# Keys, slots of scores and slots of carried keys by head, on 64 columns of TensorE's array each

**Profiler page.** How to read it: one execution, slowest core, us unless ns; L and a number is a source line. 1 busy time by engine, 2 the same in 40 slices (tenths; PEclk the granted TensorE clock), 3 DMA queues, 4 the chain that set the end, 5 groups by cost and what they waited for, 6 DMA issues and landing times.

```text
span 1310.5 us, 21956 instructions
## 1 busy us (share of the span) xinstructions
PE 1301.9 (99%) x8644; PEld 1150.5 (88%) x8644; DVE 934.2 (71%) x1887; ACT 534.5 (41%) x1551; POOL 426.4 (33%) x390
## 2 busy tenths in 40 slices
PE   9999999999999999999999999999999999999998
PEld 7888888888988888888888888888888898988886
DVE  6777777777777777777777677777777777767654
ACT  5634443344334443444334434444334434632221
POOL 4412342154223431234225422343123413442211
PEclk9999999999999999999999999999999999999999
DMA  7002100010000100010001000010000110000000
GB/s 239 27 33 82 33 17 2 1 57 17 1 1 25 33 17 2 25 33 17 1 1 55 8 13 2 25 33 18 1 25 25 65 34 1 1 1 33 33 33 33
DMA packets 20023, 36.04 MB, mean 28 GB/s; under 512 B 3024, under 2 KB 3024, under 8 KB 19920
## 3 DMA queue, kind: packets, MB, share of 16 engines
q1 hardware_dynamic: 19920, 34.63, 8.1%
HBM read 30.43 MB, written 4.19 MB: 26 GB/s over the span
## 4 chain that ended last, share of the span: by engine, by line
PE 99%; DVE 1%; issue 0%; ACT 0%; POOL 0%; POOLq 0%; DVEq 0%
PE p L1059 15%; PE p L1060 15%; PE p L1061 15%; PE t L1144 5%; PE o L1328 3%; PE s L1212 3%; PE xb L1281 3%; PE p L1212 2%; PE o L1264 2%; PE t L1328 2%; PE o L1266 2%; PE s L1155 2%; PE s L1636 2%; PE s L1156 2%; PE s L1157 2%; PE s L1637 2%
## 5 line engine op out<-in xcount | busy, mean ns | idle before, releaser
L1059 PE MATMUL p<-wvg_hi,xt_hi 128*128 128x512 f32 x508 | 201.5, 397 | 0.0
L1060 PE MATMUL p<-wvg_lo,xt_hi 128*128 128x512 f32 x508 | 198.5, 391 | 0.0
L1061 PE MATMUL p<-wvg_hi,xt_lo 128*128 128x512 f32 x508 | 197.9, 390 | 0.0
L554 POOL TENSOR_TENSOR orstd<-ovar,minus_half 128x8 f32<-128x8 f32 x32 | 52.4, 1637 | 424.8 <-DVE ovar L1010 424.8
L516 POOL TENSOR_TENSOR s_lo<-sums,s_hi 128x512 fp32r<-128x512 f32 x64 | 83.0, 1298 | 225.9 <-ACT s_hi L645 225.9
L1059 PE MATMUL p<-xt_hi,wsqk_hi 128*128 128x512 f32 x376 | 149.4, 397 | 0.0
L1060 PE MATMUL p<-xt_lo,wsqk_hi 128*128 128x512 f32 x376 | 146.9, 391 | 0.0
L1061 PE MATMUL p<-xt_hi,wsqk_lo 128*128 128x512 f32 x376 | 146.6, 390 | 0.0
L620 ACT ACTIVATE v_tok<-p 128x256 f32<-128x256 f32 x128 | 49.6, 387 | 220.8 <-PE p L1061 217.8
L908 DVE COPY hv<-xb 64x128 f32<-64x128 f32 x192 | 55.1, 287 | 89.4 <-PE xb L1281 88.1
L1061 PEld LDWEIGHTS p<-wvg_hi,xt_lo 128*128 128x128 f32 x508 | 95.4, 188 | 20.7
(11 more groups left out here) (284 smaller groups left out, 3549.9 us busy)
## 6 DMA issues: line engine op xcount, KB each, us to landing
raw<-in_Wvg SPq DMA_DIRECT2D x32, 256.0 KB, 2.7
raw<-in_Wsqk SPq DMA_DIRECT2D x24, 256.0 KB, 2.7
raw<-in_L_attn_Wo SPq DMA_DIRECT2D x16, 256.0 KB, 2.9
acc<-in_x SPq DMA_DIRECT2D x4, 1024.0 KB, 5.7
out<-acc SPq DMA_DIRECT2D x16, 256.0 KB, 2.0
acc<-in_x_turned SPq DMA_DIRECT2D x3, 1024.0 KB, 8.8
acc<-in_x_turned SPq DMA_DIRECT2D x4, 256.0 KB, 4.1
v_raw<-in_L_ffn_V SPq DMA_DIRECT2D x1, 1024.0 KB, 5.5
```

What stands on the lines that cost most here:

```text
L554: nc.gpsimd.tensor_tensor(orstd[:], ovar[:], minus_half[:], ALU.pow).then_inc(orstd_done, 1)
L1059: nc.tensor.matmul(out_, lh, rh, start=(k == 0), stop=False)
L1060: nc.tensor.matmul(out_, lh, rl, start=False, stop=False)
L1061: last = nc.tensor.matmul(out_, ll, rh, start=False, stop=(k == n - 1))
```

**Starting point.**

| | before |
|---|---|
| time, median of 3 | 1312.45 us |
| the profiled execution: its time, its span | 1312.18 us, 1310.5 us |
| TensorE (PE) busy | 1301.9 us, 99%, 8644 matmuls |
| VectorE (DVE) busy | 934.2 us, 71% |
| ScalarE (ACT) busy | 534.5 us, 41% |
| GpSimd (POOL) busy | 426.4 us, 33% |
| granted TensorE clock | full in every slice |

**Reference program.**

```python
z = cumlogsumexp(s)                      # over tokens, by slot
p = exp(s - z);  g = exp(z_before - z)
hk = hk * g[None, :] + k[:, None] * p[None, :]
ok = q @ hk                              # 64 slots per token and head
pv = softmax(ok)
hv = hv * g[:, None] + p[:, None] * v[None, :]
o = pv @ hv
```

**Modification.** Running keys, scores times slots, and carried keys times queries are done head by head, each with weights of 64 columns, the two heads at the two halves of the output partitions. The first result now stands with slots on partitions. It is scaled there by `rz_t` and then turned to tokens on partitions, and maximum, subtraction and exponential are done on that; the turn of `1/z` and its copy on ScalarE go. The exponential is turned back unscaled, and `1/z` is multiplied in from the bank on VectorE, where a ScalarE copy stood. The three kinds of products stand in one stretch, after the turns of the block before. VectorE's and ScalarE's orders around them are changed accordingly, and GpSimd's `sums_low` of half 0 moves behind two of the values.

```diff
@@ -343,7 +342,7 @@
         SB = [bank("s0"), bank("s1")]
         OB = bank("o")
         XB = bank("xb")
-        E_BANK, K_BANK, RZ_BANK, Y_BANK, PZ_BANK = TB[0], SB[1], TB[0], (TB[1], TB[0]), TB[1]
+        E_BANK, K_BANK, OK_BANK, Y_BANK, PZ_BANK = TB[0], SB[1], SB[1], (TB[1], TB[0]), TB[1]
@@ -657,6 +655,8 @@
             act.wait_ge(k_turned, cell.count(1, 1))
             nc.scalar.activation(k_tok[:].rearrange("p c n -> p (c n)"), K_BANK[:, 0:(CH - 1) * P],
                                  ACT.Copy).then_inc(k_tok_done, 1)
+            act.wait_ge(e_tok_done, cell.count(1, 1))
+            slots_high(act)
...
             values_scalar(act, cell, 1)
-            act.wait_ge(rz_turned, cell.count(1, 1))
-            nc.scalar.activation(rz_tok[:].rearrange("p c n -> p (c n)"), RZ_BANK[:], ACT.Copy).then_inc(rz_tok_done, 1)
-
             if not first(cell):
                 y_high(act, cell, 0)
                 y_high(act, cell, 1)
-                sums_high(act, cell, 0)
-                act.wait_ge(ok_summed, cell.count(1, 1))
-                slots_high(act)
-                values_high(act, cell, 0)
+            values_high(act, cell, 0)
             values_high(act, cell, 1)
             if not first(cell):
+                sums_high(act, cell, 0)
                 sums_high(act, cell, 1)
...
-            act.wait_ge(pz_turned, cell.count(1, 1))
-            nc.scalar.activation(pz_t[:], PZ_BANK[:], ACT.Copy).then_inc(pz_t_done, 1)
...
@@ -912,32 +899,30 @@
                 kept(dve, cell, c, hk_summed, hk_kept, hk[:, c, :], XB[:, 0:P], own[:])
 
             gate_vector(dve, cell, 0)
+            gate_vector(dve, cell, 1)
             keep_keys(0)
-            gate_vector(dve, cell, 1)
             keep_keys(1)
             if not first(cell):
                 y_low(dve, cell, 0)
-                y_sums(dve, cell, 0, meanwhile=lambda: keep_keys(2))
+            keep_keys(2)
+            if not first(cell):
                 y_low(dve, cell, 1)
-            else:
-                keep_keys(2)
-
-            flat = ok[:].rearrange("p c h m -> p (c h m)")
+
             groups = ok[:].rearrange("p c h m -> p (c h) m")
             if first(cell):
...
             dve.wait_ge(ok_summed, cell.count(1, 1))
-            dve.wait_ge(rz_tok_done, cell.count(1, 1))
-            nc.vector.tensor_tensor(flat, OB[:], rz_tok[:].rearrange("p c n -> p (c n)"),
-                                    ALU.mult).then_inc(ok_scaled, 1)
+            dve.wait_ge(rz_done, cell.count(1, 1))
+            nc.vector.tensor_tensor(okt[:], OB[:], rz_t[:], ALU.mult).then_inc(ok_scaled, 1)
             if not first(cell):
                 add_m24(dve, cell, 0)
-            dve.wait_ge(ok_scaled, cell.count(1, 1))
-            nc.vector.tensor_reduce(top[:], groups, AX_X, ALU.max).then_inc(top_done, 1)
-            if not first(cell):
+                y_sums(dve, cell, 0)
                 y_sums(dve, cell, 1)
+            dve.wait_ge(ok_turned, cell.count(1, 1))
+            by_token = OK_BANK[:].rearrange("p (g m) -> p g m", m=M)
+            nc.vector.tensor_reduce(top[:], by_token, AX_X, ALU.max).then_inc(top_done, 1)
             dve.wait_ge(top_done, cell.count(1, 1))
-            nc.vector.tensor_tensor(groups, groups,
+            nc.vector.tensor_tensor(groups, by_token,
                                     top[:].rearrange("p (g a) -> p g a", a=1).broadcast_to([P, 2 * CH, M]),
                                     ALU.subtract).then_inc(ok_less_top, 1)
...
-            nc.vector.tensor_tensor(pz[:].rearrange("p c h m -> p (c h m)"), flat,
-                                    rz_tok[:].rearrange("p c n -> p (c n)"), ALU.mult).then_inc(pz_done, 1)
...
                 add_u3(dve, cell)
+            dve.wait_ge(pz_turned, cell.count(1, 1))
+            nc.vector.tensor_tensor(pz_t[:], PZ_BANK[:], rz_t[:], ALU.mult).then_inc(pz_t_done, 1)
...
@@ -1235,39 +1221,48 @@
 
                 if c > 0:
                     pe.wait_ge(hk_kept, cell.count(CH - 1, c))
-                nc.tensor.matmul(XB[:, 0:P], k_tok[:, c, :], e_tok[:, c, 1:3, :].rearrange("p h m -> p (h m)"),
-                                 start=(c == 0), stop=True, skip_group_check=True).then_inc(hk_summed, 1)
+                elif first(cell):
+                    pe.wait_ge(xb_zeroed, 1)
+                for h in range(2):
+                    mm = nc.tensor.matmul(XB[h * DK:(h + 1) * DK, h * M:(h + 1) * M], k_tok[:, c, h * DK:(h + 1) * DK],
+                                          e_tok[:, c, 1 + h, :], start=(c == 0), stop=True, skip_group_check=True)
+                mm.then_inc(hk_summed, 1)
+
+            def slots_of_scores(c):
+                for h in range(2):
+                    nc.tensor.matmul(OB[h * M:(h + 1) * M, tokens(c)], e_tok[:, c, 1 + h, :], ws_t[:, c, h, :],
+                                     start=(c == 0), stop=True, skip_group_check=True)
+
+            def slots_of_carried(c):
+                pe.wait_ge(hk_kept, cell.count(CH - 1, c))
+                for h in range(2):
+                    mm = nc.tensor.matmul(OB[h * M:(h + 1) * M, tokens(c)], hk[:, c - 1, h * M:(h + 1) * M],
+                                          q_t[:, tokens(c)], start=False, stop=True, skip_group_check=True)
+                return mm
 
             token_proj(pe, cell, 0)
             token_proj(pe, cell, 1)
             pe.wait_ge(e_tok_done, cell.count(1, 1))
             pe.wait_ge(k_tok_done, cell.count(1, 1))
-            running_keys(0)
-
-            pe.wait_ge(rz_done, cell.count(1, 1))
-            turned(RZ_BANK, [rz_t[:, tokens(c)] for c in range(CH)], rz_turned)
             if not first(cell):
                 turned_y(pe, cell, 0)
+                turned_y(pe, cell, 1)
+            running_keys(0)
+            pe.wait_ge(scores_masked, cell.count(2, 2))
+            slots_of_scores(0)
+            slots_of_scores(1)
             running_keys(1)
-
-            pe.wait_ge(scores_masked, cell.count(2, 2))
-            for c in range(CH):
-                if c == 2 and not first(cell):
-                    pe.wait_ge(rz_tok_done, cell.count(1, 1))
-                    turned_y(pe, cell, 1)
-                if c == 2:
-                    running_keys(2)
-                o = OB[:, c * P:(c + 1) * P]
-                if c > 0:
-                    pe.wait_ge(hk_kept, cell.count(CH - 1, c))
-                    nc.tensor.matmul(o, q_t[:, tokens(c)], hk[:, c - 1, :], start=True, stop=False)
-                nc.tensor.matmul(o.rearrange("p (h m) -> p h m", h=2), ws_t[:, c, 0, :], e_tok[:, c, 1:4:2, :],
-                                 start=(c == 0), stop=False)
-                mm = nc.tensor.matmul(o.rearrange("p (h m) -> p h m", h=2), ws_t[:, c, 1, :], e_tok[:, c, 0:3:2, :],
-                                      start=False, stop=True)
+            slots_of_scores(2)
+            slots_of_scores(3)
+            running_keys(2)
+            slots_of_carried(1)
+            slots_of_carried(2)
+            mm = slots_of_carried(3)
             mm.then_inc(ok_summed, 1)
             if not first(cell):
                 rows_first(pe, cell)
+            pe.wait_ge(ok_scaled, cell.count(1, 1))
+            turned(OK_BANK, [okt[:, tokens(c)] for c in range(CH)], ok_turned)
...
-            pe.wait_ge(pz_done, cell.count(1, 1))
-            turned(PZ_BANK, [pz[:, c, :, :].rearrange("p h m -> p (h m)") for c in range(CH)], pz_turned)
+            pe.wait_ge(exp_done, cell.count(1, 1))
+            turned(PZ_BANK, [ok[:, c, :, :].rearrange("p h m -> p (h m)") for c in range(CH)], pz_turned)
```

More of the change, by code:

```diff
@@ L297, in attention @@
         k_tok = sb("k_tok", [P, CH - 1, P])
-        rz_tok = sb("rz_tok", [P, CH, P])
+        okt = sb("okt", [P, T])
         hk = sb("hk", [P, CH - 1, P])
         ok = sb("ok", [P, CH, 2, M])
-        pz = sb("pz", [P, CH, 2, M])
+        rz_t = sb("rz_t", [P, T])
         v_tok = sb("v_tok", [P, CH, VW])
@@ L325, in attention @@
         pz_t = sb("pz_t", [P, T])
-        rz_t = sb("rz_t", [P, T])
-        sb("rest", [P, CH * DV])
+        sb("rest", [P, 2 * CH * DV])
         ws_t = sb("ws_t", [P, CH, 2, P])
@@ L372, in attention @@
         own_done = sem("own_done")
+        xb_zeroed = sem("xb_zeroed")
         gn_half = sem("gn_half")
@@ L377, in attention @@
         s_proj, q_proj, k_proj, vg_proj = sem("s_proj"), sem("q_proj"), sem("k_proj"), sem("vg_proj")
-        e_turned, k_turned, rz_turned = sem("e_turned"), sem("k_turned"), sem("rz_turned")
+        e_turned, k_turned, ok_turned = sem("e_turned"), sem("k_turned"), sem("ok_turned")
         y_turned, pz_turned = sem("y_turned"), sem("pz_turned")
@@ L386, in attention @@
             sem("q_done"), sem("k_done"), sem("v_done"), sem("th_done"), sem("gate_done"))
-        e_tok_done, k_tok_done, rz_tok_done = sem("e_tok_done"), sem("k_tok_done"), sem("rz_tok_done")
+        e_tok_done, k_tok_done = sem("e_tok_done"), sem("k_tok_done")
```

(18 more changed lines are left out.)

**Predicted.** The prediction took TensorE to bound the kernel, at 99% of the chain of waits. Per cell 1.2 - 0.4 - 0.3 = 0.5 us, 16 us in 32 cells, gave 1297 us, range 1282 to 1314.

**Effect.** Run time stayed within half a per cent, down by 0.21%.

The changed kernel takes 1309.81 us (median of 16 runs, 1309.34 to 1310.46), the kernel before 1312.59 us in the same comparison (16 runs, 1312.28 to 1313.11): ratio 0.9979, 95% interval 0.9971 to 0.9986. It is faster by 2.8 us, or 0.2%; 16 us were forecast. The time is inside the forecast range, but that range reached up to 1314 us, above the kernel before; the gain is about a sixth of the forecast.

The account below looks back on a forecast made before the run.

Parts of the forecast that it names:

- The later sums and exponential keep slack: After the stretch: row products (over 2 us) hide the 0.69 us scaling, and sums and exponential, though later, delay nothing.
- TensorE bounds; gaps elsewhere are free: Whole kernel: TensorE is 99% of the chain of waits, so only its own sequence counts.
- Half-array pairs by columns run side by side: Keys, scores and carried products: column pairs expected to overlap like row pairs, eight products in 0.89 us.
- Gross gain 1.2 us a cell: Changed stretch: 14 full products, 3.1 us, become ten half-array pairs, 1.9 us.
- 0.4 us a cell for the switch to half-array products and back: Entering and leaving half-array work: first group after each switch takes 1.09 and 1.13 us instead of 0.89.
- 0.3 for the running keys: Keys' chain: each step waits for a product to drain, about 0.3 us, and VectorE's mask, 0.29; 0.3 us allowed.
- The subtraction ahead of the third mask: On VectorE: a 0.56 us subtraction now stands before the keys' third mask, with less TensorE work as cover.
- Four turns of `1/z` go, four of the scaled result come: TensorE's turns in each cell: removed and added ones cancel, 0.44 us against 0.44.
- 32 equal cells: Whole kernel: the net gain of 0.5 us counted once per cell, 32 times, 16 us.

**Why the prediction was wrong.**

The main cause of the measured outcome: the faster products and the turn of the scaled result left TensorE, which bounds the kernel, 0.39 us less a cell, and 0.21 of that was taken again by a wait that the change made itself. TensorE's second row products (the sums times Wo) stood until GpSimd had the low parts of the sums, which VectorE now adds up later. With only VectorE's four sums of half 0 moved ahead of the scaling of the first result, the changed kernel took 1301.3 us instead of 1309.8: 8.5 us, three times the change's own gain of 2.8 us. Of the 13 us that the forecast had too much, the wait is about half.

- **"The later sums and exponential keep slack."** This is the step that failed. The exponential did keep slack, the sums did not. Those of half 0 were moved behind the scaling of the first result on VectorE; then follow a copy on ScalarE and 1.3 us for each half on GpSimd, where the two halves now come one behind the other, and the second row products wait for both. There was hardly any slack to begin with: in the kernel before GpSimd ended the second half at 632.71 us and TensorE took it at 632.82 (median of the cells 0.10 us; when TensorE waits for it, the distance is 0.05). The change moved the sums back and TensorE's use of them forward. Each cell lost 0.21 us against before (the gap 0.35 to 0.53, the products 1.50 to 1.53); taking the wait away gave 0.27, as 0.06 of it had been there before. The prediction asserted the slack without a row, and followed no chain over the two other engines.
- **TensorE bounds; gaps elsewhere are free.** TensorE's busy share stayed at 99%, but what the prediction drew from it, that only TensorE's own sequence counts, did not hold: its share of the chain of waits fell from 99% to 95%, and moving four sums on VectorE changed the time by 8.5 us. What ScalarE's dropped copies (534.5 to 490.2 us busy) are worth was not tested by itself.
- **Half-array pairs by columns run side by side.** Right: four such products with 128 columns streamed take 0.44 us, with 7 ns between the starts in a pair, and with the same products on the whole array the changed kernel took 1328.9 us, 19 us more. The Trainium skill has matmuls on different tiles of the array, by rows or by columns, run at the same time ("TensorE: Matmul & The Clock Gate", Part 3); this trace agrees.
- **Gross gain 1.2 us a cell.** About right: the products go from 3.04 us (4.35 less 0.87 and 0.44 of turns) to 1.88 by count, 1.16.
- **0.4 us a cell for the switch to half-array products and back, 0.3 for the running keys, each of which waits for VectorE's mask of the one before.** The sum was nearly right, 0.76 against 0.7; the parts were the other way round. With the three keys issued at once, without waiting for the masks, the stretch of keys, scores and carried keys shrank by 0.36 and the third mask's wait, 0.16, was still in it, so the chain costs about 0.5; in and out are about 0.25 (0.10 in the last turns of y, 0.05 in the next products, about 0.1 at the exit). The Trainium skill has changing the tiling mode drain TensorE ("TensorEngine Tiling (Array Packing)", Key Properties); the weight loads stand idle for 0.17 us at each change here, and not at the same places with whole-array products, which fits. The subtraction ahead of the third mask, which the prediction feared, cost nothing in the changed kernel: the masks start 0.73 us apart with it, and 0.72 apart in the first cell, which has none.
- **Four turns of `1/z` go, four of the scaled result come.** Right, 0.44 against 0.44. In total the stretch of products and this turn gave 0.39 us a cell instead of 0.5.
- **32 equal cells.** The first one has no row products to cover the scaling and takes 1.5 us more. With two subtractions on VectorE moved behind its scaling, its wait went from 1.4 to 0.8 us in the trace; the time, 1310.1 us against 1309.8, does not show that.

The sum, over 31 cells: forecast -15.5 us; the stretch gave 0.11 less a cell (+3.4), the second row products wait (+6.5), small shifts elsewhere 0.04 (+1.2), the first cell (+1.5): -2.9 us, against 2.8 measured. With the wait of the sums taken away and two of the three keys done on the whole array around the turns of y, the kernel took 1297.3 us. That is the time forecast, but for another kernel, and so it does not bear the forecast out.

**What to carry to other kernels.**

When a change takes time out of the bounding engine, look up for every later operand of that engine when it was ready and when it was used before: a margin of 0.1 us is none, and the operand may hang on three engines in a row. A chain of small steps between two engines (product, mask, product) needs other work of the length of one round trip between its steps; making that cover twice as fast uncovers the chain, and here half of the 1.2 us that the faster products bring was gone. Group work of a different array mode, but let other work of that mode stand between the dependent steps.

**What the runs showed of the hardware.**

- Two fp32 products on 64 columns each, same rows of the array, different halves of the output partitions of one bank, run fully side by side: eight records in 0.44 us, with their eight weight loads in 0.42, and 7 ns between the starts of the two. The Trainium skill has loads overlap with products in flight only when the row group differs ("TensorE: Matmul & The Clock Gate", Part 3, What overlaps and what doesn't); here the row group is the same, the loads run under products in flight and the pitch is that of pairs by rows, so the measurement decides.
- A pair that streams 64 columns takes 0.11 to 0.12 us when it is queued behind others, and 0.17 from start to start at the head after a wait. So a wait costs some 0.05 us more than the time until the operand is there.
